# Four-layer graph network: boundary sums, node product, norm and table products of layers 1 to 3 run in four parts of the nodes

**Trace summary.** One profiled execution on the slowest core, in us unless ns is written; L12 is line 12 of the kernel. 1 busy time (PEld: TensorE's weight loads), 2 busy tenths in 40 slices (PEclk: granted clock), 3 DMA queues, 4 the chain that ended last, 5 costly groups with the idle time before them and its releaser, 6 DMA issues.

```text
span 4492.5 us, 96156 instructions
## 1 busy us (share of the span) xinstructions
PE 2868.4 (64%) x9766; PEld 2024.6 (45%) x9766; DVE 2393.5 (53%) x7799; ACT 1698.1 (38%) x6590; POOL 3100.0 (69%) x3305
## 2 busy tenths in 40 slices
PE   5566676766646666666677666666668666666665
PEld 4456565655534444444444444444444344444444
DVE  6577777777644444444475444444446444444444
ACT  3244444444443333333374333333333333333332
POOL 3777777777457777777634777777772677777775
PEclk9687768777655555555587555555558655555555
DMA  4555555555232222222224222222224322222222
GB/s 142 135 137 136 137 135 136 137 136 136 53 75 55 55 55 55 55 55 55 47 113 146 55 55 55 55 55 55 55 54 175 98 55 55 55 55 55 55 55 69
DMA packets 209802, 376.56 MB, mean 84 GB/s; under 512 B 68123, under 2 KB 130333, under 8 KB 209262
## 3 DMA queue, kind: packets, MB, share of 16 engines
q0 software_dynamic: 114240, 265.85, 24.1%
q1 hardware_dynamic: 95022, 105.77, 7.9%
HBM read 304.28 MB, written 67.09 MB: 83 GB/s over the span
## 4 chain that ended last, share of the span: by engine, by line
PE 32%; DMA 24%; issue 21%; DVE 9%; POOL 8%; DVEq 3%; ACT 1%; POOLq 1%; ACTq 0%; SPq 0%
PE ps L1389 21%; DMA span<-t_d,idx 21%; POOL span L945 7%; PE ps L1415 2%; PE ps L1330 2%; DMA span<-qv_d,idx 2%; PE ps L1416 2%; PE ps L1288 2%; DVE onehot L552 2%; DVEq L445 1%; DVE SUMS L676 1%; POOL rows L945 1%; PE ps L1354 1%; POOL span L933 1%; DVE SUMS L725 1%
## 5 line engine op out<-in xcount | busy, mean ns | idle before, releaser
L933 POOL DMA_INDIRECT span<-t_d,idx x2304 | 2175.1, 944 | 848.9 <-PE ps L1389 449.5
L1389 PE MATMUL ps<-span,onehot 128*128 128x128 f32 (+1 forms) x4692 | 1788.5, 488 | 1125.1 <-issue 647.5
L1389 PEld LDWEIGHTS ps<-span,onehot 128*128 128x128 f32 x4692 | 1170.1, 311 | 1744.5 <-issue 1091.8
L1044 ACT ACTIVATE rows<-span 128x128 f32 (+1 forms) x2346 | 728.0, 310 | 1903.6 <-DMA span<-t_d,idx 1849.5
L725 DVE TENSOR_TENSOR SUMS<-SUMS,ps 128x128 f32 (+1 forms) x2346 | 678.8, 289 | 1269.9 <-PE ps L1389 1253.1
L552 DVE TENSOR_SCALAR onehot<-iota_row,col 128x128 f32<-128x128 f32 x2346 | 747.5, 319 | 366.7 <-PE ps L1389 354.7
L945 POOL DMA_INDIRECT span<-qv_d,idx x672 | 641.8, 955 | 209.9 <-issue 190.4
L1330 PE MATMUL ps<-work,onehot 128*128 128x133 f32 x1664 | 373.3, 372 | 197.1 <-DVE SUMS L676 173.8
L1053 ACT ACTIVATE onehot<-iota_row,near 128x128 f32<-128x128 f32 x832 | 303.0, 396 | 381.1 <-PE ps L1330 371.9
L1028 ACT ACTIVATE idx<-col 128x1 int32 (+1 forms) x2304 | 427.8, 187 | 3.0
L1330 PEld LDWEIGHTS ps<-work,onehot 128*128 128x128 f32 x1664 | 309.2, 261 | 243.2 <-DVE SUMS L676 204.5
(11 more groups left out here) (204 smaller groups left out, 1690.6 us busy)
## 6 DMA issues: line engine op xcount, KB each, us to landing
span<-t_d SPq DMA_DIRECT2D x3584, 0.5 KB
t_d<-rows SPq DMA_DIRECT2D x98, 512.0 KB, 2.6
span<-t_d,idx POOLq DMA_INDIRECT x2304
span<-t_d SPq DMA_DIRECT2D x1792, 0.5 KB
work<-near_d SPq DMA_DIRECT2D x208, 128.0 KB, 3.3
span<-qv_d,idx POOLq DMA_INDIRECT x672
qv_d<-rows SPq DMA_DIRECT2D x49, 132.0 KB, 1.7
rows<-qv_d,idx POOLq DMA_INDIRECT x160
```

Source lines behind the costliest of these rows:

```text
L933: g.indirect_dma_start(ring[:, k % RING, 0:width], None, table, bass.IndirectOffsetOnAxis(ap=idx[:, k % RING:k % RING + 1], axis=0)).then_ ...
L1044: a.activation(where[:, bass.ds(at, 1), 0:width], rows_in.rearrange("p (a f) -> p a f", a=1), ACT.Copy).then_inc(done, 1)
L1389: t.matmul(ps[k % RING][:, 0:width], onehot[:, k % RING, :], rows_in, start=True, stop=True).then_inc(g["summed"], 1)
```

**Timings so far.**

| what | value |
|---|---|
| time, median of 3 runs | 4504.5 us (4500.38 to 4505.31) |
| the profiled execution: its own time, its span | 4494.36 us, 4492.5 us |
| busy share PE, DVE, ACT, POOL | 64%, 53%, 38%, 69% |
| layers 1 to 2: first table product in the chain | 2303.07 us |
| layers 1 to 2: one tile of table products in the chain (2319.43 to 2321.52, 2323.57 to 2325.62) | 2.05 to 2.09 us |
| layers 2 to 3: first table product in the chain | 3407.81 us |
| layers 2 to 3: one tile of table products in the chain (3415.83 to 3417.66) | 1.83 us |
| granted TensorE clock 2290 to 2300, 2320 to 2400, 3395 to 3405, 3430 to 3490 us | 0.50, 1.00, 0.54, 1.00 |

**Reference program.**

```python
h = relu(layernorm(x)); x = x + attention(h)                 # layer 0
h = relu(layernorm(x))                                       # layer 1
m = dinv[src]*dinv[dst] * (h[dst] + (h[dst]*h[src]) @ W1.T + b1)
x = x + leaky_relu(segment_sum(m, dst))
h = relu(layernorm(x))                                       # layer 2: 8 relations
msg = (h @ W2[r])[src, rel] * sigmoid((h @ gate[r])[src, rel]) * weight1
x = x + relu(segment_sum(msg, dst))
h = relu(layernorm(x))                                       # layer 3: 8 relations
x = x + (h + segment_sum((h @ W3[r])[src, rel], dst))
```

**Patch.** The stages between layers 1 and 2 become one loop over 17 slots. A slot does a group of boundary sums, one step each of several node batches, and from slot 5 on two tiles of the norm and the table products. The norm is taken for four parts of the nodes (batches 0-1, 2-4, 5-8, 9-12), each as soon as its statistics are there; the square root and reciprocal of ScalarE and VectorE become a bit shift, a subtraction and three Newton steps on VectorE. Between layers 2 and 3 the same is done in a loop over the 16 batches of boundary sums. GpSimd instead of VectorE adds layer 1's result to X, and clears `SUMS` in pieces. The one-hot matrices of the boundary sums are built inside the gather passes of layers 2 and 3 (one every 16 edge tiles) and no longer beside the table products. Some PSUM banks are used singly where they were used in pairs (turned node batch, node product, turned tile of layer 2, gates); the table rows of layer 3 and `hb8` have other places in SBUF.

```diff
+NODE_ENDS = (1, 4, 8, BATCHES - 1)
+NODE_SLOTS = BATCHES + 4
+EDGE_ENDS = (2, 6, 11, XBATCH - 1)
+FIRST = 3
+def extras_due(t):
+    return range(0, 4) if t == 0 else range(3 * t + 1, min(3 * t + 4, XBATCH))
+def tile_steps(slot, ready, last):
+    first = 2 * (slot - ready) - FIRST
+    return range(first, NODE_TILES if slot == last else first + 2)
+def steps(slot, ready, last, stages):
+    for i in tile_steps(slot, ready, last):
+        for lead, body in stages:
+            if 0 <= i + lead < NODE_TILES:
+                body(i + lead, (i + lead) % TILES, (i + lead) // TILES)
...
# VectorE
+            def norm_part(done, a, b, name):
+                norm_stats(done, a, b)
+                var, to, t = ln[:, 3, a:b], rstd[:, a:b], ln[:, 1, a:b]
+                link(v.tensor_scalar(to.bitcast(I32), var.bitcast(I32), 1, None, ALU.arith_shift_right))
+                link(v.tensor_scalar(to.bitcast(I32), to.bitcast(I32), -1.0, RSQRT_SEED, ALU.mult, ALU.add))
+                for _ in range(3):
+                    link(v.scalar_tensor_tensor(t, to, -0.5, to, ALU.mult, ALU.mult))
+                    link(v.tensor_tensor(t, t, var, ALU.mult))
+                    link(v.scalar_tensor_tensor(to, t, 1.5, to, ALU.add, ALU.mult))
+                link(v.scalar_tensor_tensor(shift[:, a:b], ln[:, 0, a:b], -0.5, to, ALU.mult, ALU.mult), name)
...
-                staged(v, PASS_TILES, RING, [(AHEAD, lambda s, k, r: build(s, k, g["summed"], g["onehot"], weighted)),
-                                             (0, add(width, g))], {0: windows})
+                more = [(0, lambda s, k, r, *_: build_extra(onehot_x, weighted)(r, 0, 0) if k == RING else None)] * hots
+                staged(v, PASS_TILES, 2 * RING, [(AHEAD, lambda s, k, r: build(s, k, g["summed"], g["onehot"], weighted)),
+                                                 (0, add(width, g))] + more, {0: windows}, group=RING)
...
-            tile_batches(v, [(2, p1_y), (1, p1_z), (0, batch_stats(p1)), (1, node_add(p1, y8))])
-            norm_stats(p1["stats"])
-            norm_scale(2)
-            staged(v, NODE_TILES, TILES, [(2, hT_copy(d2)), (1, d2_add), (1, d2_gate), (0, d2_out), (0, build_extra(onehot_x, True))])
+            for t in range(NODE_SLOTS):
+                for e in extras_due(t):
+                    extra_add(e, F + 1, g1, 4 + e % VSLOTS)
+                if 0 <= t - 2 < BATCHES:
+                    p1_y(*batch_of(t - 2))
+                if 0 <= t - 3 < BATCHES:
+                    p1_z(*batch_of(t - 3))
+                if 0 <= t - 4 < BATCHES:
+                    stats_y(*batch_of(t - 4))
+                if t - 4 in NODE_ENDS:
+                    n = NODE_ENDS.index(t - 4)
+                    norm_part(p1["stats"], *NODE_PARTS[n], f"two{n}")
+                if t >= NODE_ENDS[0] + 4:
+                    steps(t, NODE_ENDS[0] + 4, NODE_SLOTS - 1, [(2, hT_copy(d2, (0,))), (1, d2_add), (1, d2_gate), (0, d2_out)])
...
+            for e in range(XBATCH):
+                extra_add(e, F, gr2, 2 + e % 2)
+                p2_x(e * XB + 1, XB, e + 2)
+                p2_stats(e * XB + 1, XB, e + 2)
+                if e in EDGE_ENDS:
+                    n = EDGE_ENDS.index(e)
+                    norm_part(p2["stats"], *EDGE_PARTS[n], f"three{n}")
+                if e >= EDGE_ENDS[0]:
+                    steps(e, EDGE_ENDS[0], XBATCH - 1, [(2, hT_copy(d3)), (0, d3_out)])
...
# GpSimd
-            tile_batches(g, [(1, p1_in), (0, add_bias)])
-            zero([(p1["hbd"], BATCHES), (p1["inn"], BATCHES)])
+            for t in range(NODE_SLOTS):
+                if 0 <= t - 1 < BATCHES:
...
+                    p1_in(b, k, r, n)
+                    add_bias(b, k, r, n)
+                if 0 <= t - 3 < BATCHES:
+                    add_y(*batch_of(t - 3))
+                if 0 <= t - 4 < BATCHES:
...
+                    zero_tiles(b * TILES, b * TILES + n, [(p1["hbd"], b + 1), (p1["inn"], b + 1)])
...
# ScalarE
-            staged(a, NODE_TILES, TILES, [(3, normed(d2)), (1, d2_exp), (0, d2_out)])
+            for t in range(1, NODE_SLOTS):
+                if 0 <= t - 1 < BATCHES:
+                    scale_hb(*batch_of(t - 1))
+                    turn_y(*batch_of(t - 1))
+                if 0 <= t - 2 < BATCHES:
+                    scale_y(*batch_of(t - 2))
+                if t >= NODE_ENDS[0] + 4:
+                    steps(t, NODE_ENDS[0] + 4, NODE_SLOTS - 1, [(3, parted(d2, NODE_PARTS, "two")), (1, d2_exp), (0, d2_out)])
...
-            staged(a, NODE_TILES, TILES, [(3, normed(d3)), (0, d3_out)])
+            for e in range(EDGE_ENDS[0], XBATCH):
+                steps(e, EDGE_ENDS[0], XBATCH - 1, [(3, parted(d3, EDGE_PARTS, "three")), (0, d3_out)])
...
# TensorE
+            turn_y, product_y = node_product(p1, w1T[:], p1["y"], (2, 2), (3, 3))
+            stages = relations(d2, w2, True)
+            for slot in range(NODE_SLOTS):
+                for e in extras_due(slot):
+                    extra_product(g1, e, F + 1, 4 + e % VSLOTS, VSLOTS)
+                if 0 <= slot - 2 < BATCHES:
+                    product_y(*batch_of(slot - 2))
+                if 0 <= slot - 1 < BATCHES:
+                    turn_y(*batch_of(slot - 1))
...
+                if slot >= NODE_ENDS[0] + 4:
+                    steps(slot, NODE_ENDS[0] + 4, NODE_SLOTS - 1, stages)
...
+            for e in range(XBATCH):
+                extra_product(gr2, e, F, 2 + e % 2, 2)
+                if e >= EDGE_ENDS[0]:
+                    steps(e, EDGE_ENDS[0], XBATCH - 1, stages)
```

More of the change, by code:

```diff
@@ L78, with extras_for, batch_of @@
 T_BURST = 6
+NODE_ENDS = (1, 4, 8, BATCHES - 1)
+NODE_PARTS = [(a * TILES, min(b * TILES + TILES, NODE_TILES)) for a, b in zip((0, 2, 5, 9), NODE_ENDS)]
+NODE_SLOTS = BATCHES + 4
+EDGE_ENDS = (2, 6, 11, XBATCH - 1)
+EDGE_PARTS = [(0 if a == 0 else 1 + XB * a, 1 + XB * (b + 1)) for a, b in zip((0, 3, 7, 12), EDGE_ENDS)]
+FIRST = 3
+RSQRT_SEED = float(0x5f3759df)
+def extras_due(t):
+    return range(0, 4) if t == 0 else range(3 * t + 1, min(3 * t + 4, XBATCH))
+def extras_for(b, n):
+    return -(-(b * TILES + n - 1) // XB)
+def tile_steps(slot, ready, last):
+    first = 2 * (slot - ready) - FIRST
+    return range(first, NODE_TILES if slot == last else first + 2)
+def batch_of(b):
+    return b, b % 2, b // 2, min(TILES, NODE_TILES - b * TILES)
+def steps(slot, ready, last, stages):
[3 more added lines that the diff above has]
+                body(i + lead, (i + lead) % TILES, (i + lead) // TILES)
 NO_NODE = 1 << 20
@@ L339, in graph_layers @@
         y8 = ring[:, 4:8, :].rearrange("p (k a) (b f) -> p k (a b) f", k=2, b=2)
-        hb8 = big[:, 0:2 * TILES * F].rearrange("p (k t f) -> p k t f", k=2, t=TILES)
+        o += ASSISTS * P + 2 * (F + 1)
+        hb8 = span[:, o:o + 2 * TILES * F].rearrange("p (k t f) -> p k t f", k=2, t=TILES)
         xrows = onehot[:].rearrange("p r f -> p (r f)")[:, 0:4 * P]
@@ L343, in graph_layers @@
         rel_out = rows[:, 0:TILES * RELS * F].rearrange("p (k f) -> p k f", k=TILES)
+        rel_out3 = span[:, 0:TILES * RELS * F].rearrange("p (k f) -> p k f", k=TILES)
         ps = [ctx.enter_context(nc.psum_tensor(f"ps{i}", [P, 512], F32)) for i in range(8)]
@@ L356, in graph_layers @@
         act_step = sem("act_step")
-        ROOTS = (1, 3, 7, 8)
+        ROOTS = (1, 3)
         pe_prep = sem("pe_prep")
@@ L714, in build @@
             def build(s, k, done, sig, weighted=False):
+                k = k % RING
                 at_least(v, done, s - RING + 1)
@@ L727, in add, with extra_add, sum_pass @@
                 return body
[L729 to L746, removed]
+            def extra_add(b, width, g, bank):
+                v.wait_ge(g["summed"], b * XB + (PASS_TILES + XB))
+                to = SUMS[:, b * XB + 1:b * XB + 1 + XB, 0:width]
+                v.tensor_tensor(to, to, ps[bank][:, 0:XB * width].rearrange("p (a f) -> p a f", a=XB), ALU.add).then_inc(g["added"], 1)
+            def sum_pass(g, n, width, weighted, hots):
                 v.wait_ge(s_zeroed, n + 1)
-                staged(v, PASS_TILES, RING, [(AHEAD, lambda s, k, r: build(s, k, g["summed"], g["onehot"], weighted)),
-                                             (0, add(width, g))], {0: windows})
+                more = [(0, lambda s, k, r, *_: build_extra(onehot_x, weighted)(r, 0, 0) if k == RING else None)] * hots
+                staged(v, PASS_TILES, 2 * RING, [(AHEAD, lambda s, k, r: build(s, k, g["summed"], g["onehot"], weighted)),
+                                                 (0, add(width, g))] + more, {0: windows}, group=RING)
                 v.wait_ge(g["added"], PASS_TILES)
-                add_extra(width, g, after)
             sums_h = SUMS[:, :, 0:HEADS * HW].rearrange("p t (h e) -> p t h e", h=HEADS)
@@ L804, in _ @@
             v.wait_ge(s_scratch, 16 * 8)
-            sum_pass(g1, 2, F + 1, False)
+            sum_pass(g1, 2, F + 1, False, False)
             def p1_y(b, k, r, n):
@@ L810, in p1_y @@
```

(120 more changed lines are left out.)

8 lines of the change are left out of this document (1 added, 7 removed).

**Predicted.** GpSimd's gathers pace the passes; TensorE's table products take most of both stretches, with ScalarE setting the first stretch's mixed slots. Winning 3 us in the first and 9 us in the second: 4504.5 - 3 - 9 = 4492.5 us, range 4470 to 4513.

**Outcome.** Run time stayed within half a per cent, up by 0.21%.

| | before | after |
|---|---|---|
| time, median of 14 runs each | 4502.8 us (4499.3 to 4506.5) | 4514.4 us (4509.5 to 4518.6) |
| ratio to before, 95% interval | 1 | 1.0021 (1.0014 to 1.0028) |
| the profiled execution: its own time, its span | 4494.36, 4492.5 us | 4513.65, 4511.0 us |
| busy share PE, DVE, ACT, POOL | 64%, 53%, 38%, 69% | 64%, 53%, 38%, 69% |

What follows compares the result with a forecast made beforehand.

Steps and rivals of the forecast that it cites:

- The first table product: Start of each stretch: first product at about +36 us in the first stretch, +14 us in the second.
- A slot with two tiles and a node batch: First stretch: ScalarE carries 6.8 us a slot, 7.2 with hand-overs; nine such slots are 65 us for 18 tiles.
- A slot of the second stretch: Between layers 2 and 3: lighter slots of 4.2 us, paced by TensorE.
- The passes: Gather passes, paced by GpSimd while VectorE waits: 48 one-hot builds moved into each of two passes should cost nothing.
- The mechanism of the stalls: At each part's norm: VectorE's inverse root, 18 dependent steps of some 0.2 us, adds stalls.
- the size of the stalls: Norms: 3.9 us a part, 1.5 hidden, three times: 7 us in the first stretch; 8 us in the second's sum.
- a lead of TensorE: First stretch, at each part's norm: TensorE's lead hides 1.5 of the 3.9 us of VectorE's steps.
- its own terms made 1.4 us won in the first stretch: First stretch: 36 + 65 + 7 + 62 = 170, plus the store 3; no more than 1 to 3 us won.
- the forecast left 166: First stretch outside the 7 us of stalls: first product 36, nine slots 65, thirty tiles 62, store 3 us.
- it left 113: Second stretch outside the 8 us term: 14 + 2 + 46 + 48 + 3, from a sum of 121 against 130.
- the expected gain: Both stretches: hiding work ahead of the table products, 68 and 35 us, wins 3 and 9 us.
- The way to the other side: First stretch: four in-order streams in lockstep, slots of 9 us, GpSimd slowing VectorE: 4515 us; slower had chance 0.15.

**Why the prediction was wrong.**

The forecast was 4492.5 us, 12 us under the 4504.5 us known then, with a range of 4470 to 4513; measured were 4514.4 us, 0.21% slower than before. The kernel is slower because each part's norm is one block of 18 linked steps on VectorE, in front of the copies that TensorE's next tile needs, three times in the middle of each stretch (the first from the end of layer 1's gather pass to layer 2's, the second from there to layer 3's). TensorE stands still at each block and its products are slower behind it. With those steps dealt out between the tiles, the same work, the kernel took 0.998 of the time before; with 16 of the 18 left out 0.9942; as the change has them 1.0021.

**What held.** The first table product was put 36 and 14 us after the first boundary sum; it came at 39.1 and 13.5. A slot with two tiles and a node batch was put at 7.2 us, set by ScalarE; it took 6.8 to 7.0. A slot of the second stretch was put at 4.2 and took 4.32. The passes were expected not to change, and with the passes' part of the change alone the kernel before took 1.0006 (0.9997 to 1.0014). The mechanism of the stalls, linked steps on VectorE that hold up TensorE, was named as well.

**What failed: the size of the stalls.** The forecast took 3.9 us for the 18 steps of a part, let a lead of TensorE hide 1.5 us of them, for which it named no row, and so put the three stalls at 7 us in the first stretch and at 8 us in the second. In the trace after, the two slots with a norm in the first stretch took 14.1 and 12.2 us where the others took 6.9, and the last norm cost 5.0 (9.1 us for two tiles of 2.05): 17.5 us. In the second, the two slots with a norm took 8.7 and 9.3 us where the others took 4.32, and the last norm cost 6.7 (14.7 us for a boundary sum of 0.67 and four tiles of 1.83): 16.1 us. Together 33.6 us where 15 had been forecast. TensorE stood still for 20.7 us of them (12.3 and 8.4, beyond what it does in a slot without a norm); the other 12.9 us, what is left, are products that ran slower behind the gaps. So the idle time was right for the second stretch, and two things were left out:

- In the first stretch GpSimd's tensor operations run beside the block. The second part's block took 6.2 us, with steps of 1.15 and 1.19 us that take 0.17 alone; TensorE's gap there was 6.46 us. The Trainium skill ("SBUF — State Buffer", section "SBUF: two separate sides") states that GpSimd and a VectorE operation that has two inputs in SBUF, or runs in a two-port mode, take a shared port pair as an exclusive lock for a whole instruction; the trace agrees: both steps ended with the GpSimd operation that had begun just before them, at 2294.65 beside 2294.63 and at 2295.88 beside 2295.85 us.
- After each of the six gaps TensorE ran at the lower of its two clocks (2.4 and 1.2 GHz) for some microseconds: the granted clock there was 0.50 to 0.56 over 2 us and more. In the second stretch the tile behind one gap took 3.65 us instead of 1.88. In the two stretches together the same matrix instructions took 263.0 us instead of 254.0. The Trainium skill ("TensorE: Matmul & The Clock Gate", section "What's actually happening") has the low clock as the default that activity releases; here the granted clock of both stretches was 0.87 after the change and 0.91 with the steps dealt out.

The forecast was 18.6 us short there, and that is nearly the whole miss (besides, its own terms made 1.4 us won in the first stretch, 174.4 - 173, and its total counted 3). Outside the stalls the first stretch took 164.1 us (181.6 - 17.5) where the forecast left 166, and the second 115.3 (131.4 - 16.1) where it left 113. In the first, terms that were off cancelled: the first product came 3 us late, and the last three slots, with few node batches left, took 15.1 us and not 3 x 7.2.

**Where the expected gain went.** The overlap works: with the norms' arithmetic nearly gone the two stretches took 287.5 us against 316.6 before, 29.1 us less, of which some 8 us are the two norms that the kernel before pays itself. The norms in four parts took 37.3 us back. About half of that, 18.9 us, comes from the steps standing in one block: with them dealt out the stretches took 305.9 us instead of 324.8. 11.9 us come from the ten steps by which the root on VectorE is longer than with ScalarE's help, since with the root back on ScalarE the stretches took 312.9 us and the kernel 0.9994 of before (0.9984 to 1.0003). These two overlap and are not to be added.

**The way to the other side** was named as slots of 9 us in lockstep, with GpSimd slowing VectorE, at 4515 us. The time came out there, but not in that way: the slots without a norm ran at 6.9 us. GpSimd did slow VectorE, inside the norms. And with the nodes in one part, where no table tile runs beside the node batches, the kernel took 1.0023 of before (1.0013 to 1.0034): a batch took 4.85 us instead of 3.27 there, with GpSimd, which now has the addition, busy for 4.25 of them. Overlapping boundary sums and node product alone won nothing.

**What stays open.** The addition to X was not put back on VectorE with the four parts kept, so its share in the change is not measured; nor is that of the PSUM banks that are used singly. What GpSimd's operations add to the norms was read from the steps, and no run took them away. Up to 6 us of the loss could still lie in the passes by the timed run. Gaps of much the same length were followed by the lower clock in some places and not in others, and the runs do not show what decides it.

**What to carry to other kernels.**

When one stage is cut into parts so that the next can start early, the small serial work between them (a norm, a scan, a root) is paid once per part and in the order of an engine that feeds the busiest one: price the gap that it makes there, the operations of other engines that lengthen its steps, and the slower products after the gap, not the block alone. Read the gap from the busy engine's own timeline: the chain of waits passes over work that ran at the same time. Deal such steps out between the pieces of work that feed the busy engine. And before moving an operation to an engine that seems free, add up that engine's time in the stage that it will share.

**What the runs showed of the hardware.**

- Behind a gap of TensorE of 2.0 us (and 0.25 us more) the granted clock was 0.54, and the next tile took 3.65 us instead of 1.88. With the root on ScalarE three gaps of 2.0 us at the same places were followed by a granted clock of 1.00, 1.00 and 0.55. The second stretch became 9.8 us shorter so, 5.8 of them by quicker products.
- Tiny steps of VectorE (128x12) went from 0.17 to 1.19 us beside GpSimd's tensor operations of 128x512. In the kernel before one such step (128x49) took 3.28 us and ended, at 3404.37 us, with GpSimd's clearing of `SUMS` (5.53 us, to 3404.32).
- Two executions of one kernel had gather passes of 2874.0 and 2883.7 us together; a difference of traces as small as this needs a second trace of before.
